# Injection ahead of the variances, and the turn of the maxima behind the key projection, in one attention layer of a decoder kernel

**Trace summary.** How to read it: one execution, slowest core, us unless ns; L and a number is a source line. 1 busy time by engine, 2 the same in 40 slices (tenths; PEclk the granted TensorE clock), 3 DMA queues, 4 the chain that set the end, 5 groups by cost and what they waited for, 6 DMA issues and landing times.

```text
span 1428.1 us, 35852 instructions
## 1 busy us (share of the span) xinstructions
PE 1273.5 (89%) x13189; PEld 1066.0 (75%) x13189; DVE 853.7 (60%) x2071; ACT 570.3 (40%) x1272; POOL 638.7 (45%) x885
## 2 busy tenths in 40 slices
PE   5999879989999999989999999689989999549895
PEld 4777658977777788768989999667767887448674
DVE  4888833348888788757311121379866788744335
ACT  2555545424444555633222222135444555314220
POOL 4455531036664455620233333268764444355253
PEclk9999989989999999999999999899999999869997
DMA  6000000020000000001699999510000000069933
GB/s 258 3 2 0 2 31 1 1 93 17 16 12 2 9 17 11 20 9 45 228 327 317 344 333 325 186 54 27 8 13 20 24 30 17 18 199 356 278 101 111
DMA packets 47376, 137.88 MB, mean 97 GB/s; under 512 B 6925, under 2 KB 29646, under 8 KB 41104
## 3 DMA queue, kind: packets, MB, share of 16 engines
q1 hardware_dynamic: 32944, 110.37, 22.0%
q0 software_dynamic: 7536, 19.67, 4.4%
q10 hardware_dynamic: 6768, 6.16, 1.3%
HBM read 119.54 MB, written 17.56 MB: 96 GB/s over the span
## 4 chain that ended last, share of the span: by engine, by line
PE 55%; DVE 22%; issue 9%; POOL 5%; DMA 5%; ACT 2%; DVEq 0%; SPq 0%; POOLq 0%; ACTq 0%
PE ps L1118 10%; PE ps L1352 10%; PE ps L1036 7%; DVE negmax L1794 6%; PE ps L1364 5%; PE ps L1080 4%; PE ps L1060 3%; PE ps L981 3%; DMA row_in<-rows_of,from_u 3%; PE ps L984 2%; PE ps L922 2%; PE ps L1087 2%; DVE u L1760 2%; PE ps L969 1%; POOL gn L887 1%
## 5 line engine op out<-in xcount | busy, mean ns | idle before, releaser
L1418 ACT ACTIVATE probsT_all<-ps 128x1024 f32<-128x1024 f32 x128 | 131.1, 1024 | 165.1 <-PE ps L984 165.1
L1794 DVE TENSOR_REDUCE negmax<-ps 128x8 f32<-128x1024 f32 x128 | 156.0, 1218 | 45.7 <-PE ps L981 45.3
L1352 PE MATMUL ps<-hT,w_tile 128*128 128x128 f32 x1304 | 164.6, 281 | 10.7 <-issue 5.3
L1352 PEld LDWEIGHTS ps<-hT,w_tile 128*128 128x128 f32 x1304 | 156.6, 197 | 14.0 <-issue 13.2
L984 PE MATMUL ps<-qe,kf 32*128 32x256 f32 x1280 | 151.4, 384 | 0.0
L981 PE MATMUL ps<-kf,qe 32*128 32x128 f32 x2048 | 146.8, 282 | 0.0
L981 PEld LDWEIGHTS ps<-kf,qe 32*128 32x128 f32 x2048 | 128.2, 188 | 1.6 <-issue 0.8
L758 POOL TENSOR_SCALAR eps_sum<-mv 128x1 f32<-128x1 f32 x112 | 25.4, 227 | 220.5 <-DVE mv L1731 131.0
L984 PEld LDWEIGHTS ps<-qe,kf 32*128 32x128 f32 x1280 | 109.5, 187 | 3.9 <-issue 2.7
L2356 DVE TENSOR_TENSOR h_in<-ps,act_sb 128x512 f32<-128x512 f32 x39 | 27.0, 692 | 140.0 <-PE ps L1352 126.5
L1411 ACT ACTIVATE hT<-ps,vecs 128x128 f32<-128x128 f32 x142 | 47.1, 385 | 143.7 <-PE ps L1337 118.6
(11 more groups left out here) (287 smaller groups left out, 3232.0 us busy)
## 6 DMA issues: line engine op xcount, KB each, us to landing
w_tile<-in_w_f SPq DMA_DIRECT2D x29, 1536.0 KB
w_tile<-in_w_f SPq DMA_DIRECT2D x47, 385.0 KB
y_back<-in_w_f SPq DMA_DIRECT2D x10, 1536.0 KB
back_of<-w_odd ACTq DMA_DIRECT2D x47, 128.0 KB
ctxT<-in_ctxT SPq DMA_DIRECT2D x32, 128.0 KB, 2.0
rows_of<-nv SPq DMA_DIRECT2D x32, 128.0 KB, 1.7
w_even<-in_w_att SPq DMA_DIRECT2D x3, 1024.0 KB, 7.0
y_back<-back_of SPq DMA_DIRECT2D x6, 512.0 KB, 5.4
```

Source lines behind the costliest of these rows:

```text
L1352: last = mm(ps[:, 2 * which + at.two, fc * P:(fc + 1) * P], w[:, col:col + P], rowT[:, at.two, c, :], start=c == 0, stop=c == KC - 1)
L1418: nc.scalar.activation(half_of(probsT_all, half), ps[:, 2:4].rearrange("p b n -> p (b n)"), ACT.Exp, scale=HD ** -0.5).then_inc(S["probs"], 1)
L1794: nc.vector.tensor_reduce(m, ps[:, 0:2].rearrange("p b (h k) -> p (b h) k", h=HB), AX.X, ALU.max, negate=True).then_inc(S["s_max"], 1)
```

**Starting point.**

- median of 3 runs: 1434.56 us (1434.55 to 1436.48)
- profiled execution: 1429.93 us
- its span: 1428.1 us
- mean granted TensorE clock: 0.961
- busy, of the span: PE 89%, PEld 75%, DVE 60%, ACT 40%, POOL 45%
- from 80 to 120 us (first layer): PE 36.28 us of 40, DVE 33.53, POOL 23.48, ACT 21.95; granted clock 1.00

**Task.**

```python
h = _ln(x, ln1_g, ln1_b)
qkv = h @ w_qkv + b_qkv
q, k, v = jnp.split(qkv, 3, axis=-1)          # 16 heads of 16
...
scores = jnp.einsum('bnihd,bnjhd->bnhij', qb, kc) * scale
scores = jnp.where(mask, scores, -jnp.inf)
attn = jax.nn.softmax(scores, axis=-1)
ob = jnp.einsum('bnhij,bnjhd->bnihd', attn, vc).reshape(B, T, C)
x = x + ob @ w_out + b_out
h2 = _ln(x, ln2_g, ln2_b)
m = jax.nn.gelu(h2 @ w1 + b1, approximate=False) @ w2 + b2
return x + m
```

**Patch.** VectorE: in the first layer the injection moves ahead of both variances; the split signals TensorE after its fourth operation instead of its fifth. TensorE: in the first layer the maxima are turned after the key projection instead of before it. ScalarE, in all layers: the rows are turned in and the logits taken ahead of the rounded copy of the normed block (`norm_high`).

```diff
@@ TensorE, step
                 if 2 in at:
                     project(at[2], False, normed(at, -3))
-                if now and now.l != RET:
+                if now and now.l not in (ATT0, RET):
                     turn_maxima(now)
                 if 2 in at:
                     project(at[2], True)
+                if now and now.l == ATT0:
+                    turn_maxima(now)
                 if out:
                     turn_sums(out)
@@ ScalarE, step
                 if now:
                     exp(now, 1)
-                norm_high(normed(at))
                 if 3 in at:
                     turn_in(at[3])
                 take_logits(normed(at))
+                norm_high(normed(at))
                 if now:
                     weighed(now)
@@ VectorE, split_maxima
                     link(cut_short(hi, m), 2)
                     link(tt(lo, m, hi, ALU.subtract), 3)
-                    link(cut_short(lo, lo), 4)
-                    tt(m, hi, lo, ALU.add).then_inc(S["nm_sb"], 1)
+                    cut_short(lo, lo).then_inc(S["nm_sb"], 1)
+                    wait(dve, "nm_sb", tile)
+                    tt(m, hi, lo, ALU.add).then_inc(S["dve_nm"], 1)
                     return
@@ VectorE, zero_keys
-                    wait(dve, "nm_sb", tile)
+                    wait(dve, "dve_nm", tile)
@@ VectorE, step
                 first = rooted(at)
+                if now and now.l == ATT0:
+                    inject(now)
                 if first and not first_crossed(first[0]):
                     variance(first[0])
                 norm_variance(normed(at))
                 if first and not (first[0].l == RET and first[0].t == 0):
                     combine_next(at)
-                if now:
+                if now and now.l != ATT0:
                     inject(now)
```

**Outcome.** The edit cost 0.83% of the run time.

| | before | after |
|---|---|---|
| median of 9 runs each | 1434.55 us (1427.39 to 1436.65) | 1444.69 us (1438.87 to 1450.19) |
| profiled execution / its span | 1429.93 / 1428.1 us | 1450.02 / 1448.2 us |
| injections of the first layer, first to last start | 28.9 to 186.6 us | 29.2 to 200.8 us |
| mean of 12 middle steps, injection to injection | 10.79 us | 11.84 us |

The ratio of the two sets of runs is 1.0083, 95% interval [1.0059, 1.0107]: the change costs 8.5 to 15.3 us; the medians lie 10.1 us apart. The profiled execution of after is the second slowest of its kernel, so its 20 us more is not the effect. The last injection of the first layer is 14.2 us later (200.8 - 186.6), of which 13.9 us come behind the first injection.

A forecast was written before the change was run, and what follows sets the result against it. The prediction took VectorE to close the first attention layer's loop of about 10.8 us per block; 13 steps x 0.85 us = 11 us slower, with zero for later layers, gave 1445.5 us, range 1438 to 1450.

The forecast's parts named there:

- TensorE's waits for the injection are not what sets the pace: First attention layer: the step is VectorE's own work plus one stretch of TensorE scores; VectorE had 0.0 us idle before the injection.
- The rival: First layer: earlier injection removes TensorE's wait before the scores, 13 x 0.5 = 6.5 us gained, 1428 us; faster by over 0.2%: 0.09.
- half a us on average: First layer, steady steps: VectorE's wait for TensorE's scores before a maxima reduction, 9.7 us over 21.
- some 0.5 us earlier: First layer: how much sooner VectorE's injection itself comes in a step after the change.
- VectorE's idle time, "an estimated 0.8 to 1.0 us per step": First layer: VectorE idles from 112.1 to 112.9 to 113.1 before the injection, delaying the next first maxima reduction by that time.
- ScalarE's new order, which had no term in the sum: First layer: rows come a few tenths earlier, but TensorE is still weighing values then; no gain counted.
- the later layers, where the forecast counted zero too: Layers after the first attention layer: ScalarE's new order was counted as zero.
- The signal one operation earlier "gives nothing back": First layer: signalling the maxima one 0.2 us operation earlier gains nothing, since the turn then waits for TensorE's order.
- The steps times their number: First layer: 13 of 16 blocks have both a projection and a block three ahead; 13 x 0.85 = 11 us slower.

**Why the prediction was right, and which of its terms were off.**

The forecast was 1445.5 us, slower by 11 us; 1444.69 us was measured, the ratio 1.0083 with the interval [1.0059, 1.0107].

**The main cause, shown.** The change makes VectorE wait for the turned maxima: 1.24 us before each injection of the first layer, where it waited for nothing before. VectorE closes the loop of that layer, so the wait goes into the step: 11.84 us instead of 10.79. It takes both reorderings. The kernel before with ScalarE's new order alone has steps of 10.57 us. With the turn behind the keys and the injection put back behind the variances, there was no wait, the step was 10.53 us and the kernel 1430.8 us (the kernel before, beside it: 1432.5). With the injection first and the turn put back between queries and keys, the wait was 0.36 us, the step 10.99 us and the kernel 1429.6 us: about 0.4 us a step, which the time does not show. Both together cost 1.27 us a step over the 10.57. With the turn of the maxima moved behind the turn of the sums as well, the wait was 1.69 us and the step 12.27 us (1453.0 us in a single run). In all three kernels that inject first, the step less the wait is 10.58 to 10.63 us.

That TensorE now also waits for the output, 6.2 us over nine steps, is not the cause: with the turn moved further that wait was the same and the step 0.43 us longer, and VectorE's first maxima reduction of a step, the one behind the output, had no idle time before it in either.

**"TensorE's waits for the injection are not what sets the pace": right.** Those waits of the matmuls fell from 5.3 us over ten to 0.9 us over four between 55 and 165 us, and the kernel became slower. The rival, that the earlier injection saves 0.5 us a step and VectorE's wait is absorbed by its later wait for the scores, failed at the second half: that later wait is 0.88 us before each second maxima reduction in both kernels. The forecast's "half a us on average" spread it over the first reductions too, which have none. The forecast also had the injection some 0.5 us earlier; in the step read it was 0.2.

**VectorE's idle time, "an estimated 0.8 to 1.0 us per step": mis-sized.** It was 1.24 us. The forecast had the turn start 1.88 us behind the start of the query projection; it was 1.89, so that term held. It had the injection start 1.93 to 2.13 us behind it, by the turn's own 0.27 us; over the nine steps from 55 to 165 us it was 2.25 on average, because from the start of the turn to the start of the injection 0.31 to 0.43 us pass, 0.36 on average. And VectorE was free at 1.00 us on average, not at the 1.13 that was counted, for the reason of the next point.

**ScalarE's new order, which had no term in the sum: wrong for the first layer.** The forecast looked only at when TensorE gets the rows. But the order moves GpSimd's low-half subtraction away from VectorE's split of the maxima, and with this order alone a step took 10.57 us instead of 10.79. So one term was too small and another was missing, of opposite sign; 1.05 us a step is what remained, where the sum of the forecast had 0.85 us for 13 steps. The layer as a whole nearly adds up by the measured terms: VectorE waited 16.6 us before 14 injections, ScalarE's order alone took 2.6 us off the layer, which leaves 14.0 us, and 13.9 were measured from the first injection to the last. For the later layers, where the forecast counted zero too, the time with this order alone (ratio 0.9989, interval [0.9969, 1.0008]) shows neither a gain nor a loss.

**The signal one operation earlier "gives nothing back": right.** In the steps from 55 to 160 us the turn starts 0.96 to 1.00 us behind the query projection in the kernel before, and 0.99 to 1.00 with the earlier signal and the turn put back.

**The steps times their number is not the whole, and the forecast's closeness is in part luck.** By the measured 1.05 us, 13 steps give 13.7 us and not the 11 of the forecast; the medians show 10.1. The last injection of the layer came 14.2 us later in the profiled executions, but the next stage began only 10.2 us later: its first low part was computed at 219.9 us instead of 209.7. So the end of the layer gave back 4 us that the forecast had no term for, beside the 2.6 us by which the 13 steps cost more than forecast. The windows view from 180 to 230 us (busy us and count of each engine, then granted TensorE clock) shows, before:

```profile
180.00:230.00 50.00, 42.11 (x281) 32.05 (x280) 18.83 (x42) 27.27 (x50) 12.54 (x19) 0.86 0.07 22
```

and after:

```profile
180.00:230.00 50.00, 40.90 (x391) 29.66 (x390) 26.99 (x65) 29.57 (x57) 19.88 (x30) 0.97 0.07 22
```

The mean granted clock was 0.86 there before and 0.97 after: the kernel before spent more of the sparse end of the layer at 1.2 GHz instead of 2.4. In that kernel TensorE was busy 7.65 us of the ten from 180 to 190 us, and from 190 to 195 the granted clock was 0.50. The six traces go together in this. From the last injection to the next stage the changed kernel and the one with the turn put back took 19.1 and 19.0 us, the other four 23.1 to 24.5; worked out from the granted clock in slices of 5 us from 180 to 245 us, an estimated 3.4 us were spent at the lower level in each of the first two and 14 to 17 in the others. Why the two kept the higher clock was not tested. From 600 to 650 us, the end of the second attention layer with a norm, it is the other way round, 0.93 before and 0.83 after, and there the profiled execution of after loses another 3.7 us: its last injection of that layer is 12.3 us later than before (615.1 against 602.8), the first low part of the next stage 16.0 us (642.5 against 626.5). Such stretches may be why runs of one kernel lie 9 to 16 us apart, and why this profile shows 20 us where the medians show 10; with one trace of each kernel that is not shown.

**Open.** The kernel with the turn put back was 0.28% faster than before, interval [0.995, 0.9993], though its steps are 0.2 us longer. In its one trace the end of the first layer took 19.0 us where the kernel before took 23.1, which would outweigh the steps, but this execution was also the slowest of its eight, its first injection 5.3 us late. Whether the gain is real and where it lies stays open.

**What to carry to other kernels.**

An operation moved up in an in-order engine gains nothing unless its input is ready; count from a common start when the producer delivers and when the consumer is free, for both orders together. Work that stands between a request and its answer, here 1.4 us of variances between the split and the injection, is what hides the round trip through another engine; moving it behind the answer exposes that round trip, and delaying the answer at the same time makes what is exposed longer. Look for the engine whose list of idle times is nearly empty: waits of the others, here TensorE's 0.5 us a step for the injection, can be removed without gain.

**What the runs showed of the hardware.**

- A 128x16 subtraction on VectorE took 0.17 us alone and 0.59 to 0.67 us in the seven steps where a GpSimd subtraction of 128x256 (0.72 to 0.75 us) had started before it; with GpSimd moved, the next operation, a 128x16 minimum, went from 0.167 to 0.365 us on average. In all of these cases the stretched operation ends 0.03 to 0.05 us behind GpSimd's. The Trainium skill, page "SBUF — State Buffer", section "SBUF: two separate sides", says that VectorE and GpSimd share one pair of ports as an exclusive lock, held for the whole instruction, against VectorE operations with two SBUF inputs or in a two-port mode. The trace agrees for the subtraction, which has two such inputs, by the ends just given; whether the minimum, with one input, ran in such a mode no trace shows. The order of ScalarE's work alone so shortened VectorE's chain by 0.2 us a step.
- From the start of a 128x128 turn on TensorE to the start of the VectorE operation that waits for it, 0.31 to 0.43 us passed in the nine steps of the changed kernel from 55 to 165 us, where the turn's own row has 0.27 us.
